# Chunks of 512 columns in a three-layer interaction network, and what goes with them: loads, weight parts, batches

## What was changed

A chunk has 512 columns (4 blocks) instead of 1024 (8 blocks). `xa` has two buffers and `xs` one for each of the seven tiles, so that a tile's next load waits only for its own last use; the loads of chunks 0 and 1 are all issued at the start, and `xn` is loaded in two pieces. `w1` is loaded, rounded and split in five parts of up to 8 fields instead of three of 13, and the first chunk's split stands between them. The wait for the ones in `xd` moves from SyncE and from ahead of TensorE's main loop to the first `g_sum`. The third layer takes batches of 40, 40, 40 and 8 blocks and has a bank `y2_p` of its own. The slots for the next chunk's work are moved to fit into 40 slots. The diff, cut to its core:

```diff
 
 B, F, D, S = 1024, 39, 16, 128
 N = B * D
-CH = 1024
...
 FX = F + 1
-BATCH = 32
-NBATCH = NB // BATCH
-YB = BATCH * GB
+BATCHES = (40, 40, 40, 8)
+ENDS = [sum(BATCHES[:k + 1]) for k in range(len(BATCHES))]
+YB = max(BATCHES) * GB
+W1P = 8
 
 NQ = -(-F // 4)
 ACT_GROUPS = (1, 3, 6, 8)
 DVE_GROUPS = tuple(q for q in range(NQ) if q not in ACT_GROUPS)
 RING = 5
-ZR, XR = 3, 2
+ZR = 3
 POOL_OPS = 6
...
-PE_PAIRS = {24 + 7 * t: t for t in range(NT)}
-DVE_PAIRS = {10 + 7 * t: t for t in range(NT)}
+PE_PAIRS = {9 + 4 * t: t for t in range(NT)}
+DVE_PAIRS = {4 * t: t for t in range(NT)}
 PE_G = 7
 PE_LAYER2 = {9 + n: range(5 * n, min(5 * n + 5, F)) for n in range(8)}
-ACT_O0 = 7 * NQ + 3
-DVE_O0 = 7 * NQ + 5
+ACT_O0 = 3 * NQ + 6
+DVE_O0 = 3 * NQ + 7
 ACT_Y2 = 17
 ACT_G = 8
...
+def batch_of(b):
+
+    k = next(k for k, end in enumerate(ENDS) if b < end)
+    return k, b - (ENDS[k] - BATCHES[k])
+
+
+def w1_part(q):
+
+    return slice(W1P * q, min(W1P * q + W1P, F))
+
+
+NW = -(-F // W1P)
...
         xd = sb("xd", [128, 2, BPC, GB, FX])
-        xa = sb("xa", [R3, CH])
-        xs = sb("xs", [R3, XR, CH])
+        xa = sb("xa", [R3, 2, CH])
+        xs = sb("xs", [R3, NT, CH])
         z = sb("z", [R3, ZR, CH])
         o0h = sb("o0h", [128, 2, CH], f32r)
         o0l = sb("o0l", [128, 2, CH], f32r)
...
         p_p = [ctx.enter_context(nc.psum_tensor(f"p{k}", [128, HB], f32)) for k in range(RING)]
         g_p = ctx.enter_context(nc.psum_tensor("g_p", [128, HB], f32))
         o0_p = ctx.enter_context(nc.psum_tensor("o0_p", [128, CH], f32))
-
-        w1_in = [sem(f"w1_in{q}") for q in range(3)]
+        y2_p = ctx.enter_context(nc.psum_tensor("y2_p", [128, HB], f32))
+
+        w1_in = [sem(f"w1_in{q}") for q in range(NW)]
         w2_in, w0_in, bias_in, b1_in = sem("w2_in"), sem("w0_in"), sem("bias_in"), sem("b1_in")
-        ones_in, xa_in, xn_in = sem("ones_in"), sem("xa_in"), sem("xn_in")
+        ones_in, xn_in = sem("ones_in"), [sem(f"xn_in{k}") for k in range(2)]
+        xa_in = [sem(f"xa_in{k}") for k in range(2)]
         xd_in = [sem(f"xd_in{k}") for k in range(2)]
-        xs_in = [sem(f"xs_in{k}") for k in range(XR)]
...
         def low_weights(eng, q):
 
             eng.wait_ge(w1h_ready, q + 1)
-            eng.tensor_tensor(w1l[:, 13 * q:13 * q + 13, :], w1raw[:, 13 * q:13 * q + 13, :],
-                              w1h[:, 13 * q:13 * q + 13, :].bitcast(f32), ALU.subtract).then_inc(w1l_ready[q], 1)
+            at = w1_part(q)
+            eng.tensor_tensor(w1l[:, at, :], w1raw[:, at, :], w1h[:, at, :].bitcast(f32), ALU.subtract)\
+               .then_inc(w1l_ready[q], 1)
 
         block = ctx.enter_context(nc.Block())
 
         @block.sync
         def _(sp):
             def load_xa(c):
+                if c >= 2:
+                    sp.wait_ge(z_ready, (c - 1) * NT)
+                for r in range(REP):
+                    sp.dma_start(xa[F * r:F * r + F, c % 2, :], xr[0:F, c * CH:(c + 1) * CH]).then_inc(xa_in[c % 2], 16)
+
+            def load_shifts(c, t):
                 if c:
-                    sp.wait_ge(z_ready, c * NT)
-                for r in range(REP):
-                    sp.dma_start(xa[F * r:F * r + F, :], xr[0:F, c * CH:(c + 1) * CH]).then_inc(xa_in, 16)
-
-            def load_shifts(c, tiles):
-                for t in tiles:
-                    u = c * NT + t
-                    if u >= XR:
-                        sp.wait_ge(z_ready, u - XR + 1)
-                    for r in range(rows_of(t) // F):
-                        k = REP * t + r
-                        sp.dma_start(xs[F * r:F * r + F, u % XR, :], xr[k:k + F, c * CH:(c + 1) * CH])\
-                          .then_inc(xs_in[u % XR], 16)
+                    sp.wait_ge(z_ready, (c - 1) * NT + t + 1)
+                for r in range(rows_of(t) // F):
+                    k = REP * t + r
+                    sp.dma_start(xs[F * r:F * r + F, t, :], xr[k:k + F, c * CH:(c + 1) * CH]).then_inc(xs_in[t], 16)
 
             def load_diagonal(c):
                 if c >= 2:
                     sp.dma_start(xd[D * b:D * b + D, c % 2, :, b, 0:F],
                                  xt[D * b:D * b + D, c * BPC:(c + 1) * BPC, :]).then_inc(xd_in[c % 2], 16)
 
-            def store(k):
-                sp.wait_ge(g_ready, (k + 1) * BATCH)
-                sp.dma_start(out[0:S, k * YB:(k + 1) * YB], gs[:, F, :]).then_inc(y1_stored, 16)
+            def store_y1(k):
+                at, n = (ENDS[k] - BATCHES[k]) * GB, BATCHES[k] * GB
+                sp.wait_ge(g_ready, ENDS[k])
+                sp.dma_start(out[0:S, at:at + n], gs[:, F, 0:n]).then_inc(y1_stored, 16)
+
+            def store_y2(k):
+                at, n = (ENDS[k] - BATCHES[k]) * GB, BATCHES[k] * GB
                 sp.wait_ge(y2_ready, k + 1)
-                sp.dma_start(out[S:2 * S, k * YB:(k + 1) * YB], y2[:, :]).then_inc(y2_stored, 16)
+                sp.dma_start(out[S:2 * S, at:at + n], y2[:, 0:n]).then_inc(y2_stored, 16)
 
             load_xa(0)
-            load_shifts(0, range(XR))
+            for t in range(NT):
+                load_shifts(0, t)
             with nc.allow_non_contiguous_dma(reason="short bias columns"):
                 for k, b in enumerate((b0, b1, b2)):
                     sp.dma_start(bias[:, k:k + 1], b.rearrange("(s a) -> s a", a=1)).then_inc(bias_in, 16)
             sp.dma_start(b1row[:, :], b1.rearrange("(a s) -> a s", a=1).broadcast_to([128, S])).then_inc(b1_in, 16)
-            load_shifts(0, range(XR, NT))
-            sp.dma_start(xn[:, :, :], xt).then_inc(xn_in, 16)
+            sp.dma_start(xn[:, 0:BPC, :], xt[:, 0:BPC, :]).then_inc(xn_in[0], 16)
+            load_xa(1)
+            for t in range(NT):
+                load_shifts(1, t)
+            sp.dma_start(xn[:, BPC:NB, :], xt[:, BPC:NB, :]).then_inc(xn_in[1], 16)
             sp.wait_ge(ones_set, 2)
             with nc.allow_non_contiguous_dma(reason="single ones, once"):
                 for k in range(2):
                     for b in range(GB):
                         sp.dma_start(xd[D * b:D * b + D, k, :, b, F:FX], ones[0:D, :]).then_inc(ones_in, 16)
-            sp.wait_ge(ones_in, 2 * GB * 16)
-            for c in range(NCH):
+            load_diagonal(0)
+            load_diagonal(1)
+            sp.dma_start(w2s[:, :, :], w2.rearrange("(i j) s -> j i s", j=128)).then_inc(w2_in, 16)
+            for c in range(2, NCH):
+                load_xa(c)
+                for t in range(NT):
+                    load_shifts(c, t)
                 load_diagonal(c)
-                if c == 0:
-                    sp.dma_start(w2s[:, :, :], w2.rearrange("(i j) s -> j i s", j=128)).then_inc(w2_in, 16)
-                if c + 1 < NCH:
-                    load_xa(c + 1)
-                    load_shifts(c + 1, range(XR))
-                if c and c % (BATCH // BPC) == 0:
-                    store(c // (BATCH // BPC) - 1)
-                if c + 1 < NCH:
-                    load_shifts(c + 1, range(XR, NT))
-            store(NBATCH - 1)
-            sp.wait_ge(y1_stored, NBATCH * 16)
-            sp.wait_ge(y2_stored, NBATCH * 16)
+                for k, end in enumerate(ENDS):
+                    if c - 1 == end // BPC:
+                        store_y1(k)
+                    if c - 2 == end // BPC:
+                        store_y2(k)
+            store_y2(len(ENDS) - 2)
+            store_y1(len(ENDS) - 1)
+            store_y2(len(ENDS) - 1)
+            sp.wait_ge(y1_stored, len(ENDS) * 16)
+            sp.wait_ge(y2_stored, len(ENDS) * 16)
 
...
-            for q in (1, 2):
+            for q in (1, 3):
                 low_weights(pool, q)
...
-            for q in range(3):
-                act.dma_start(w1raw[:, 13 * q:13 * q + 13, :],
-                              w1[13 * 128 * q:13 * 128 * (q + 1), :].rearrange("(i j) s -> j i s", j=128))\
+            for q in range(NW):
+                at = w1_part(q)
+                act.dma_start(w1raw[:, at, :], w1[128 * at.start:128 * at.stop, :].rearrange("(i j) s -> j i s", j=128))\
                    .then_inc(w1_in[q], 16)
...
             def copy_g(b):
-                if b and b % BATCH == 0:
-                    act.wait_ge(y1_stored, b // BATCH * 16)
+                k, n = batch_of(b)
+                if k and n == 0:
+                    act.wait_ge(y1_stored, k * 16)
                 act.wait_ge(g_summed, b + 1)
-                at = b % BATCH * GB
+                at = n * GB
                 act.activation(gs[:, :, at:at + GB], g_p[:, 0:GB * FX].rearrange("p (b f) -> p f b", b=GB),
                                ACT.Copy).then_inc(g_ready, 1)
...
-                act.activation(y2[:, :], o0_p[:, 0:YB], ACT.Identity, bias=b2x[:, 0:1]).then_inc(y2_ready, 1)
-
-            for q in range(3):
+                n = BATCHES[k] * GB
+                act.activation(y2[:, 0:n], y2_p[:, 0:n], ACT.Identity, bias=b2x[:, 0:1]).then_inc(y2_ready, 1)
+
+            for q in range(NW):
```

(98 more changed lines are left out.)

## The computation

```python
def _cin_forward(x, weights, biases):
    x0 = x
    xk = x
    fields = [F0] + CIN_SIZES          # 39, 128, 128, 128
    outs = []
    for idx, s in enumerate(CIN_SIZES):
        fk = fields[idx]
        w = weights[idx].reshape(F0, fk, s)
        out = jnp.einsum('bid,bjd,ijs->bsd', x0, xk, w) + biases[idx][None, :, None]
        outs.append(out)
        xk = out
    res = jnp.concatenate(outs[1:], axis=1)
    return jnp.sum(res, axis=-1)
```

## Baseline

| what | value |
|---|---|
| time, median of 3 (lowest to highest) | 1283.46 us (1282.14 to 1285.06) |
| the profiled execution: its time, its span | 1281.78 us, 1280.0 us |
| busy: TensorE (PE), VectorE (DVE), ScalarE (ACT), GpSimd (POOL) | 1226.1, 980.6, 664.7, 811.6 us |
| share of the span that PE was busy | 96% |
| PE in 40 slices of 32 us, tenths busy | 3679999999999999999999999999999999999997 |
| VectorE in the same slices | 1467988879748797979776797897975879797881 |
| granted PE clock in the same slices, tenths | 9889999999999999999999999999999999999998 |

### One profiled run, no edit

The page is one execution under the profiler, slowest core; times in us unless marked ns, Lnnn a source line. Parts: engine busy times, 40 slices in busy tenths (PEclk is TensorE's granted clock), DMA queues, the critical chain, the costliest instruction groups (busy, mean ns, idle before and its releaser), DMA issues.

```text
span 1280.0 us, 18401 instructions
## 1 busy us (share of the span) xinstructions
PE 1226.1 (96%) x4856; PEld 916.1 (72%) x4856; DVE 980.6 (77%) x3076; ACT 664.7 (52%) x2200; POOL 811.6 (63%) x777
## 2 busy tenths in 40 slices
PE   3679999999999999999999999999999999999997
PEld 1357777777787777777777777777778777777886
DVE  1467988879748797979776797897975879797881
ACT  1234656565535655556553565655553555555661
POOL 3245867667636676758664586666763667685771
PEclk9889999999999999999999999999999999999998
DMA  8642120212102121221302213021210312120000
GB/s 204 175 114 61 46 76 16 61 46 76 46 10 75 46 76 46 61 60 46 76 5 63 63 45 77 16 61 46 74 47 5 80 45 74 47 61 16 1 1 8
DMA packets 49751, 72.11 MB, mean 56 GB/s; under 512 B 26254, under 2 KB 33919, under 8 KB 49519
## 3 DMA queue, kind: packets, MB, share of 16 engines
q1 hardware_dynamic: 43008, 67.61, 19.9%
q10 hardware_dynamic: 6639, 3.34, 1.2%
HBM read 69.86 MB, written 1.05 MB: 55 GB/s over the span
## 4 chain that ended last, share of the span: by engine, by line
PE 84%; ACT 4%; DMA 3%; DVE 3%; issue 2%; SPq 2%; POOL 2%; ACTq 0%; POOLq 0%
PE p L377 20%; PE p L379 20%; PE p L378 20%; PE o_p L353 14%; PE o_p L399 6%; PE g_p L389 5%; ACT tm L243 2%; DMA xs<-xr 2%; DVE acc L320 2%; ACT o0h L232 1%; POOL su L204 1%; DVE z L297 1%; DMA tm<-w 1%; SPq L172 1%; SPq L135 1%
## 5 line engine op out<-in xcount | busy, mean ns | idle before, releaser
L320 DVE SCALAR_TENSOR_TENSOR acc<-p,xn,acc 128x128 f32<-128x128 f32 x2688 | 741.9, 342 | 209.1 <-PE p L379 208.0
L243 ACT ACTIVATE tm<-p,xn 128x128 f32<-128x128 f32 x2048 | 586.0, 369 | 546.1 <-PE p L379 504.2
L377 PE MATMUL p<-w1h,o0h 128*128 128x512 f32 (+1 forms) x1280 | 577.7, 451 | 23.0 <-DVE acc L320 14.7
L204 POOL TENSOR_TENSOR su<-su,tm 128x512 f32<-128x512 f32 x256 | 349.0, 1363 | 290.0 <-ACT tm L243 287.0
L379 PE MATMUL p<-w1h,o0l 128*128 128x512 f32 (+1 forms) x1280 | 501.5, 392 | 0.0
L378 PE MATMUL p<-w1l,o0h 128*128 128x512 f32 (+1 forms) x1280 | 500.6, 391 | 0.0
L377 PEld LDWEIGHTS p<-w1h,o0h 128*128 128x128 f32 x1280 | 242.2, 189 | 109.0 <-issue 26.2
L378 PEld LDWEIGHTS p<-w1l,o0h 128*128 128x128 f32 x1280 | 243.2, 190 | 76.3 <-issue 25.1
L379 PEld LDWEIGHTS p<-w1h,o0l 128*128 128x128 f32 x1280 | 241.9, 189 | 51.9
L353 PE MATMUL o_p<-z,w0s 117*128 117x512 f32 (+1 forms) x448 | 216.3, 607 | 23.2 <-DVE z L297 23.2
L200 POOL TENSOR_TENSOR su<-tm 128x512 f32<-128x512 f32 x128 | 164.5, 1285 | 101.4 <-ACT tm L243 101.4
(11 more groups left out here) (17 smaller groups left out, 106.7 us busy)
## 6 DMA issues: line engine op xcount, KB each, us to landing
xs<-xr SPq DMA_DIRECT2D x320, 156.0 KB
xa<-xr SPq DMA_DIRECT2D x48, 156.0 KB
gs<-w ACTq DMA_DIRECT2D x3, 832.0 KB, 14.6
xn<-xt SPq DMA_DIRECT2D x1, 2496.0 KB, 11.2
xd<-xt SPq DMA_DIRECT2D x128, 19.5 KB, 2.0
out<-gs SPq DMA_DIRECT2D x4, 128.0 KB, 1.8
out<-y SPq DMA_DIRECT2D x4, 128.0 KB, 1.8
w0s<-w ACTq DMA_DIRECT2D x2, 136.5 KB
```

Source lines behind the costliest of these rows:

```text
L204: pool.tensor_tensor(su[:, :], su[:, :], tm[:, k, :], ALU.add).then_inc(pool_done, 1)
L243: mul = act.activation(tm[:, k, S * j:S * j + S], p_p[g % RING][:, S * j:S * j + S], ACT.Copy, scale=xn[:, b, i:i + 1])
L320: dve.scalar_tensor_tensor(out=dst, in0=src, scalar=xn[:, b, i:i + 1], in1=dst if n else b1row[:, :], op0=ALU.mult, op1=ALU.add)\
L377: pe.matmul(dst, high, wh, start=True, stop=False)
```

## Measured

New time over old: 0.998, so close to no change.

The changed kernel takes 1280.59 us (median of 11 runs, 1279.17 to 1282.25), the kernel before 1283.46 us (1281.08 to 1285.06) beside it. The ratio is 0.998, its 95% interval 0.997 to 0.9989: 2.9 us faster, where 15 were forecast. The time lies at the upper edge of the stated range.

What follows compares the result with a forecast made beforehand. TensorE was taken to bound the kernel: 1283.5 us, minus 19 at the start, plus 2 for the third layer, plus 2 for the chunk boundaries, gave about 1268 us, range 1255 to 1281.

Steps and rivals of the forecast that it cites:

- the start was to give 19 us: Start of the kernel: steady work some 23 us earlier, less 4 us for pair tiles of the second chunk.
- the short last batch was to give back 9.5 us: Third layer's tail: 24 blocks moved into the stream, so the tail gives back some 9 to 10 us.
- the first groups of layer 2: Start: layer 2's first groups were estimated at about 28 us, against a layer 2 start of 50.26 before.
- the first g_sum as the place to wait: Start: TensorE reaches it by about 44 us and waits for the ones and the diagonal until about 50.
- the place of `w2`: Start: the second chunk's loads now stand ahead of the 2.5 MB of w2; no separate size given.
- 24 blocks more in the stream cost 11.7 us: Third layer in the stream: 192 more columns times 78 matmuls add 11.7 us.
- full clock: Third layer: matmul times reckoned at 200 ns for 256 columns, 25 in 5 us.
- the weight loads, which the prediction named as the bound: Last batch: the tail is bound by weight loads rather than columns, giving back some 9 to 10 us.
- the busy share, 239.34 of 240 us: Steady middle: TensorE bounds the kernel, so only the start, the end and TensorE's own work can move the time.
- it just fits: 31 new chunk boundaries: halved splits fit the four slots before o0h and o0l are needed; 2 us put on it.
- the strongest way to the other side: Chunk boundaries: split chain misses its slot, 0.8 us each, 25 us in all, about 1291 us; chance of slower 0.09.
- the forecast's 2 us: Steady part: 2 us added for the 31 new chunk boundaries.

## Review

### Why the prediction was wrong

The change made the kernel 2.9 us faster (1283.46 to 1280.59 us), where about 15 were forecast. The direction and the bounding engine were right: TensorE sets the time, and the start is where the change gains. The main cause of the small outcome is that the start's gain of 12.8 us was taken back elsewhere: 9.5 us by the third layer's new batches and 2.1 us by the steady part (differences of the two traces). Two steps of the forecast failed, with about 6 us each: the start was to give 19 us and gave 12.8, since the weights `w1` came late, and the short last batch was to give back 9.5 us and gave 3.2, since it ran at half the clock. With the batches put back to four times 32 blocks the changed kernel took 1271.29 us, with the next chunk's layer 1 matmuls and split a few slots earlier 1264.92 us, with its loads reordered 1264.99 us, and with all three 1239.63 us (1237.04 with a last batch of 16 blocks kept at full clock in place of the 32).

**The start: right place, too much by 6 us.** The prediction let the first groups of layer 2 begin at about 28 us and saw the first g_sum as the place to wait, for the ones and the diagonal. Layer 2 began at 37.05 us, stopped for want of free banks, went on at 47.73, and the first g_sum did not wait at all. The step that failed is the arrival of `w1`, which was taken to be ready when the first chunk was. The change issues the second chunk and all of `xn` (4.2 MB by their sizes) at once, and they are under way together with `w1`: by the view by stretch the DMA engines' busy share was 1.09 from 20 to 30 us and 0.97 from 30 to 40, the parts of `w1` took 22.9 us from issue to landing, and the last one was rounded at 43.12 us, where the kernel before had it at 28.74. VectorE splits that last part before it empties its first bank, so TensorE stood until then. With the second chunk held back until `w1` was in, the same transfers took 13.5 us, the DMA engines' share from 20 to 30 us was 0.69, and the kernel took 1274.82 us; with `w1` in three parts instead of five the last one was as late as ever (42.19 us). Whether splitting the last part later would have done as well was not run. A part of `w1` on ScalarE's queue thus took 70% longer with the second chunk and the rest of `xn` on SyncE's queue beside it; how the engines divide their time between the two queues is not seen in the runs. A second, smaller slip: at 73.12 us the kernel before had done 15 groups, not 18 (its first g_sum, behind group 18, starts at 77.13).

The prediction was right that the ones did not bound the start of the kernel before: awaiting them at first use, alone, gave 0.17%. It named the place of `w2`, but as one cause among several. Loading `w2` behind the second chunk, alone, was worth 12 us in the kernel before (1271.96 us), about what the changed start gave in all.

**The third layer: the stream's share nearly right, the end's wrong.** That 24 blocks more in the stream cost 11.7 us was nearly right (12.7). That the last batch, eight blocks instead of 32, gives back 9 to 10 us was wrong: it gave 3.2. The step that failed is the clock: the prediction reckoned with full clock, from a stretch of the kernel before in which it was granted. TensorE waits 4.2 us for the last block's sums, and behind that the granted clock is 0.50. The wait is not new: the kernel before had it, and its last batch, too, began at a lower clock (0.57 in its first stretch, 0.75 in the next) and came to 1.00 only on the way. In the changed kernel the clock stayed at 0.50 to the end: 78 matmuls of 64 columns (the profile's records, two for each of 39 in the code) took 16.90 us, nearly what 256 columns had taken (19.47). With six matmuls of the code into an unread bank in and behind that wait the granted clock stayed at 1.00, the 78 took 8.82 us, and the kernel 1272.15. So the price at full clock was about right (19.47 less 8.82 is 10.7), and also that columns no longer set it there: with 128 columns, the wait filled and the clock at 1.00, the 78 took 8.87 us, and the weight loads, which the prediction named as the bound, are shown busy 5.00 of 5.00 us with 64 columns at that clock. Why the clock stayed down for 64 columns is not shown: in the last batch of the changed kernel, which began at 0.50, TensorE is shown busy 5.00 of 5.00 us and the clock stayed there.

**The steady part: it was not full, before or after.** The prediction took the busy share, 239.34 of 240 us, for a TensorE that had nothing to gain. The distance of starts says otherwise. Eight blocks took 71.74 us before and 71.99 after, and 71.03 when the changed kernel's split stood two to three slots earlier, with the layer 1 matmuls ahead of it. So the two kernels lost 0.71 and 0.96 us in each 8 blocks, at different places. In the changed kernel it is the border of every chunk: TensorE's first matmul of a chunk starts 0.1 us after `o0l`, the low part that it needs, is done, 0.58 us after the last one instead of 0.18. The prediction's "it just fits" was wrong (it halved 1.12 and 1.28 us for the two splits, and they took 0.71 and 0.75 at the first border), and what it named as the strongest way to the other side came true in kind: the chain of splits misses its slot. A border costs 0.49 us, not the 0.8 us of that rival and not the 0.06 us of the forecast, 15 us in 31 chunks. That the steady part nevertheless lost only 2.1 us against the kernel before, as the forecast's 2 us had it, is luck: the change removed losses there that the prediction did not know of. These rows of the kernel before, its border at block 24, show a gap too (0.52 us from start to start, 0.17 inside the group):

```profile
278.78 0.34 PE L378 MATMUL p<-w1l,o0h 128*128 128x384 f32 x1
278.95 0.34 PE L379 MATMUL p<-w1h,o0l 128*128 128x384 f32 x1
279.47 0.47 PE L377 MATMUL p<-w1h,o0h 128*128 128x512 f32 x1 [0.18 <-DVE acc L320]
```

The cause there is not the size of VectorE's pieces alone, since the kernel before with pair tiles and split both in halves was 0.44% slower, but above all where they stand: for 38 slots, from the last layer 1 tile of one chunk to the first of the next, TensorE has none of the layer 1 matmuls that give VectorE time (at 225.64 us those of one tile take 1.32 us by the starts, three matmuls of a layer 2 group 0.70), and VectorE has the split and its first pair tiles just there. With the pair tiles 8 slots later the kernel before took 71.57 us for 8 blocks, and with the split in halves as well, which alone had made it slower (72.07), 71.14 us and 1265.28 us in all, of which 6.9 us come from the start. That chunks of 512 columns gain in the steady part because they mix the two engines' work more evenly, and lose it at the border, is how we read these runs; no run changes the chunk's size alone.

### What to carry to other kernels

Read a full engine by the distance of starts and not by its busy share, and compare one period of the steady part with the best period that any variant reaches: here 1% was hidden, more than the whole change gave. When loads are issued earlier, ask what else is under way beside them (here a part of `w1` took 22.9 us instead of 13.5): at the start the order of transfers was worth 12 to 16 us by itself, and the weights that everything needs first should not run beside data that is needed later. A batch made small for the sake of a short end has to be priced at the clock that it will get behind the wait ahead of it (here 0.50 instead of 1.00, 16.90 us instead of 8.82).

### What the runs showed of the hardware

- Behind a wait of 4.2 us, 78 matmul records of 64 columns ran at a granted clock of 0.50 throughout (16.90 us, in five traces), 78 of 128 columns came to 1.00 on the way (10.68 us, one trace), and 78 of 64 columns with the wait filled had 1.00 from the first (8.82 us). With the wait filled, 128 columns took 8.87 us: at the full clock twice the columns cost 0.05 us there, and behind the unfilled wait they took over a third less time.
- A gap that the profile gives as 0.24 us of idle time costs 0.49 us by the starts: the idle row counts from the modelled end of a matmul, and neighbouring matmuls overlap when there is no gap (0.34 us long, 0.18 us apart).
- Here the loss by an overfull engine did not go away when the piece that it stands behind was made smaller: it moved from the chunk's end (0.42 us) to the stretch between slots 14 and 15 of the next chunk (0.91 us by the starts), and both were gone only when VectorE's pair tiles also stood 8 slots later (8 blocks in 71.14 us instead of 71.74).
